# The bias of the exponential stages: on VectorE instead of in a TensorE product

## What was changed

The product of a matrix of ones with the bias row, which opened the bank of h, is gone. The bias row is loaded into all 128 partitions (`row`), and VectorE forms z = row * (sum of weights) + context out of the context's bank, in one operation. The statistics of the layer norm and ScalarE's scale and shift read z in place of the bank. The bank is free for the next context when z and the sum of weights have been read.

```diff
+        z = sb("z", [128, 2, D])
+        row = sb("row", [128, D])
...
+                sp.dma_start(row[:, :], core.bias_in[bias:bias + 1].to_broadcast([128, D])).then_inc(core.sem("row"), 16)
...
                         pe.wait_ge(S("h_lo"), T("h_lo", K, c - 2))
-                        pe.wait_ge(S("t"), T("t", K, c - 3))
+                        pe.wait_ge(S("rsum"), T("rsum", K, c - 3))
+                        pe.wait_ge(S("z"), T("z", K, c - 3))
...
                         pe.wait_ge(S("h_lo"), T("h_lo", K, c - 1))
-                        pe.matmul(bH[:, 0:D], core.ones[:, :], core.bias[:, bias], start=True, stop=False)
                         for kt in range(KT):
                             last = mm3(pe, bH[:, 0:D], [xh[:, kt], xl[:, kt]], [wh[:, 2, kt], wl[:, 2, kt]],
-                                       False, kt == KT - 1)
+                                       kt == 0, kt == KT - 1)
...
                         act.wait_ge(S("nq"), T("nq", K, c - 2))
-                        act.activation(t[:, c % 2], bC[:, 0:D], ACT.Identity, bias=col(c, NQ), scale=col(c, Q))\
+                        act.activation(t[:, c % 2], z[:, c % 2], ACT.Identity, bias=col(c, NQ), scale=col(c, Q))\
                             .then_inc(S("t"), 1)
...
             def _(dve):
+                dve.wait_ge(core.sem("row"), 16 * (n - 1))
...
                         dve.wait_ge(S("ctx"), T("ctx", K, c - 2))
-                        dve.bn_stats(col(c, ST, 6), bC[:, 0:D]).then_inc(S("bn"), 1)
+                        dve.wait_ge(S("t"), T("t", K, c - 4))
+                        dve.scalar_tensor_tensor(z[:, c % 2], row[:, :], bC[:, D:D + 1], bC[:, 0:D], op0=ALU.mult,
+                                                 op1=ALU.add).then_inc(S("z"), 1)
+                        dve.wait_ge(S("z"), T("z", K, c - 2))
+                        dve.bn_stats(col(c, ST, 6), z[:, c % 2]).then_inc(S("bn"), 1)
```

## What the kernel has to compute

```python
for l in range(L):                                    # L = 2
    m_left = jnp.einsum('bsh,oh->bso', h, W_left[l])
    m_right = jnp.einsum('bsh,oh->bso', h, W_right[l])
    u_left = jnp.einsum('bih,bjh->bij', h, m_left) / temper
    u_right = jnp.einsum('bih,bjh->bij', h, m_right) / temper
    u = u_left * adj_tri + u_left * diag_mask + u_right * jnp.swapaxes(adj_tri, 1, 2)
    delta_exp_u = jnp.exp(u) * adj
    attention = delta_exp_u / (jnp.sum(delta_exp_u, axis=2, keepdims=True) + 1e-10)
    h_lin = jnp.einsum('bsh,oh->bso', h, W_lin[l]) + b_lin[l]
    ctx = jnp.matmul(attention, h_lin)
    h = jax.nn.relu(_layer_norm(ctx, ln_a[l], ln_b[l]))
```

## Where the time went without the edit

| | before |
|---|---|
| time, median of 3 runs | 3183.91 us (3183.53 to 3184.43) |
| the profiled execution | 3184.81 us, span 3182.7 us |
| PE busy | 3016.2 us (95%) |
| DVE busy | 2213.9 us (70%) |
| ACT busy | 1802.5 us (57%) |
| POOL busy | 1956.3 us (61%) |
| PE, 1250 to 1600 us (first exponential stage) | busy 350.00 of 350, granted clock 1.00 |
| DVE, 1250 to 1600 us | busy 229.54 of 350 |
| PE, 1900 to 2160 us (second exponential stage) | busy 256.16 of 260, granted clock 0.99 |
| DVE, 1900 to 2160 us | busy 193.82 of 260 |
| the bias product in these stages (L661) | x128, median 338 ns |

### One profiled run, no edit

The page is one execution under the profiler, slowest core; times in us unless marked ns, Lnnn a source line. Parts: engine busy times, 40 slices in busy tenths (PEclk is TensorE's granted clock), DMA queues, the critical chain, the costliest instruction groups (busy, mean ns, idle before and its releaser), DMA issues. The chain is left out here.

```text
span 3182.7 us, 75526 instructions
## 1 busy us (share of the span) xinstructions
PE 3016.2 (95%) x22592; PEld 2937.7 (92%) x22592; DVE 2213.9 (70%) x6921; ACT 1802.5 (57%) x4952; POOL 1956.3 (61%) x2914
## 2 busy tenths in 40 slices
PE   8999995999999997999996999996999997999998
PEld 8999994999999987999996999996999997999997
DVE  6777774777777774666664777775666665777776
ACT  5555554877887773444442555553555554555555
POOL 4666664788888883555563666664444444566665
PEclk9999997999999998999998999998999998999999
DMA  4332222222222212222212332322221121222222
GB/s 158 90 91 88 88 80 67 62 62 66 66 63 60 66 44 78 67 66 63 67 51 83 97 92 91 94 85 73 64 63 60 61 63 61 80 88 87 88 91 65
DMA packets 205726, 241.12 MB, mean 76 GB/s; under 512 B 22850, under 2 KB 203074, under 8 KB 205506
## 3 DMA queue, kind: packets, MB, share of 16 engines
q1 hardware_dynamic: 205636, 239.99, 24.6%
HBM read 164.40 MB, written 75.50 MB: 75 GB/s over the span
## 5 line engine op out<-in xcount | busy, mean ns | idle before, releaser
L241 PE MATMUL bank<-w_hi,xTh 128*128 128x384 f32 x2304 | 777.4, 337 | 0.0
L242 PE MATMUL bank<-w_lo,xTh 128*128 128x384 f32 x2304 | 776.6, 337 | 0.0
L243 PE MATMUL bank<-w_hi,xTl 128*128 128x384 f32 x2304 | 774.8, 336 | 0.0
L241 PE MATMUL bank<-xTh,w_hi 128*128 128x256 f32 x1728 | 502.4, 291 | 2.1 <-DVE xTl L1133 1.2
L243 PE MATMUL bank<-xTh,w_lo 128*128 128x256 f32 x1728 | 491.6, 284 | 0.0
L242 PE MATMUL bank<-xTl,w_hi 128*128 128x256 f32 x1728 | 491.5, 284 | 0.0
L241 PEld LDWEIGHTS bank<-w_hi,xTh 128*128 128x128 f32 x2304 | 436.4, 189 | 0.0
L242 PEld LDWEIGHTS bank<-w_lo,xTh 128*128 128x128 f32 x2304 | 434.3, 188 | 0.0
L243 PEld LDWEIGHTS bank<-w_hi,xTl 128*128 128x128 f32 x2304 | 434.0, 188 | 0.0
L1054 ACT ACTIVATE e<-a,hs 128x128 f32<-128x128 f32 x768 | 298.0, 393 | 114.1 <-DVE hs L1147 114.1
L241 PEld LDWEIGHTS bank<-xTh,w_hi 128*128 128x128 f32 x1728 | 334.3, 193 | 2.9 <-DVE xTl L1133 2.5
(11 more groups left out here) (166 smaller groups left out, 8286.9 us busy)
## 6 DMA issues: line engine op xcount, KB each, us to landing
x<-scratch SPq DMA_DIRECT2D x320, 192.0 KB, 2.4
scratch<-o SPq DMA_DIRECT2D x192, 192.0 KB, 1.9
res<-scratch SPq DMA_DIRECT2D x192, 192.0 KB, 2.4
adj<-adj SPq DMA_DIRECT2D x384, 64.0 KB, 2.0
scratch<-y SPq DMA_DIRECT2D x128, 192.0 KB, 1.9
x<-x SPq DMA_DIRECT2D x64, 192.0 KB, 2.5
res<-x SPq DMA_DIRECT2D x64, 192.0 KB, 2.3
out<-o SPq DMA_DIRECT2D x64, 192.0 KB, 1.9
```

Of the source, the lines that this page charges most:

```text
L241: pe.matmul(out, lhs[0], rhs[0], start=first, stop=False)
L242: pe.matmul(out, lhs[0], rhs[1], start=False, stop=False)
L243: return pe.matmul(out, lhs[1], rhs[0], start=False, stop=last)
```

## Timing with the edit

The edit cost 0.89% of the run time.

The changed kernel takes 3212.39 us (3211.41 to 3214.99, four runs) against 3184.17 us of the kernel before: the ratio is 1.0089, 95% interval 1.0072 to 1.0107. The change costs 28 us. The profiled execution took 3211.41 us, with a span of 3209.7 us.

What follows compares the result with a forecast made beforehand. TensorE bounds both exponential stages before; VectorE's serial chain was to take over. Losses of 5 us (first stage) and 33 us (second), together 38 less a few at the ends, gave 3219 us, range 3190 to 3240.

Steps and rivals of the forecast that it cites:

- The slot saved on TensorE is lost: In both exponential stages, VectorE's chain takes over the pair's length, so removing TensorE's product of ones with bias saves nothing.
- the step that put it at up to 23 us for 128 tiles: On TensorE, the removed product costs one slot of 0.18 us per tile, at most 23 us, all on the path.
- the way to the faster side, 3161 us: Waits inside VectorE's chain absorb the passes and TensorE stays the bound, keeping all its saved slots: 3161 us; faster 0.14.
- VectorE's slack per pair is its idle time before the third low part of g: Two VectorE passes, 1.4 us per pair, exceed slack of 1.25 and 0.36 us: 5 us first stage, 33 us second.
- the copy of h stands behind t: In odd tiles, statistics lead through GpSimd's sigma, scale and ScalarE's t to the copy, for which VectorE waits 1.12 us.
- the chain runs as drawn: VectorE's serial chain runs from the even tile's low part of xT to the pair's third low part of g.
- Less a few for pairs at the ends: A few us come off the 38 us, for pairs at the ends where the chain is not yet binding.

## Looking back

### Why the prediction was right, and where it was not

Forecast were 3219 us, between 3190 and 3240, slower at 77%, against 3184.17 us before. Measured were 3212.39 us, which is slower clear of the noise (ratio 1.0089, 1.0072 to 1.0107). Lengths of a pair of tiles are distances between ScalarE's first copies of g, as means of 27 pairs in the middle of a stage: 14.03 us in the first exponential stage and 14.14 us in the second before, 14.20 and 14.69 us after. The product is TensorE's product of ones with the bias row, the pass VectorE's new operation that forms z. The other names: g are the pair's products with the left and right weights, whose last low part VectorE forms before TensorE can compute the scores; u is VectorE's sum of the two masked scores w; t is the layer norm's output, which GpSimd then multiplies by the gain and adds the shift to; y is what VectorE makes of t.

**The main cause: VectorE's two new passes per pair lengthen a serial loop, and that loop now sets the length of a pair; TensorE, the bound before, waits for it.** Without product and pass the kernel took 3170.34 us; with the pass alone added, and no product, 3212.39. The pass, with the load of its row and the new release of the bank, costs 42 us, and the removed product gives back 13. TensorE's waits for the low part of g went from 3.7 to 51.1 us on its weight loads. In the first stage the loop closes through GpSimd: without GpSimd's addition of the shift, and with every pass in place, the pair is 13.77 us, which is its length without any pass.

**"The slot saved on TensorE is lost": right.** With the product put back beside the pass, pairs stayed at 14.20 and 14.69 us. The slot was worth less than reckoned even by itself: the step that put it at up to 23 us for 128 tiles measured 13.4 us, since in even tiles the product had been covering the time until the third low part of g was there. So the way to the faster side, 3161 us, was not open even to a kernel without the pass.

**"VectorE's slack per pair is its idle time before the third low part of g, 1.25 us in the first exponential stage and 0.36 us in the second, and two passes go into it": right as a rule, with errors of size.** With the pass in even tiles only, the first stage stayed at TensorE's 13.78 us and the second grew to 14.22. With two passes the first grew by 0.18 us over before (4.8 us over 27 pairs), forecast 0.15. The second grew by 0.56 us, forecast 1.04, and the 0.48 us between them are nearly all in the traces. A pass is 0.64 us from its start to the next, not 0.7, which is 0.12 us. The slack was 0.40 us in the mean and not the 0.36 of the one row, which is 0.04. Another 0.22 us came back from y, the sum of t and the residual: in one tile of each pair it took 0.76 us before and 0.54 after, since it had been held by GpSimd, and in the shifted order no longer is. VectorE and GpSimd of the kernel before, in the second stage:

```profile
1948.31 0.46 POOL L743 TENSOR_TENSOR mask<-adjT,lowtri 128x128 f32<-128x128 f32 x1
...
1948.42 0.76 DVE L813 SCALAR_TENSOR_TENSOR y<-t,res 128x384 f32<-128x384 f32 x1
```

and of the changed kernel, at the same place of the pair:

```profile
1965.31 0.46 POOL L746 TENSOR_TENSOR mask<-adjT,lowtri 128x128 f32<-128x128 f32 x1
...
1966.07 0.54 DVE L821 SCALAR_TENSOR_TENSOR y<-t,res 128x384 f32<-128x384 f32 x1
```

The way from the third low part of g through TensorE back to the low part of xT got shorter too, from 3.16 to 3.06 us. Before, TensorE was still busy with h when that part was done, at 1943.51 + 0.69 = 1944.20, and began the scores 0.24 us later:

```profile
1944.44 0.28 PE L241 MATMUL bank<-gh,xTh 128*128 128x256 f32 x1
```

In the changed kernel it stands waiting and begins 0.05 us after the part is done (1961.31 after 1961.26). These 0.10 us count as well, and u, 0.03 us longer in one tile, takes some back. About 0.03 us per pair stay open.

**The step that failed: "the copy of h stands behind t", as the link through which the chain runs, in the first exponential stage.** With the copy put before t the kernel still took 3208.07 us, and the first stage's pair did not move from 14.20. The link that binds there is another: scale, ScalarE's t, GpSimd's product with the gain and its addition of the shift, and then VectorE's u, which in all the middle pairs ended 0.14 to 0.16 us after GpSimd's addition. Timelines of the changed kernel in the first exponential stage, one round of this loop:

```profile
1405.17 0.71 ACT L718 ACTIVATE t<-z,sm 128x384 f32<-128x384 f32 x1 [0.79 <-DVE sm L854]
...
1405.95 1.02 POOL L765 TENSOR_TENSOR t<-t,gain 128x384 f32<-128x384 f32 x1 [1.23 <-ACT t L718]
1407.05 1.01 POOL L767 TENSOR_TENSOR t<-t,gain 128x384 f32<-128x384 f32 x1
...
1407.38 0.84 DVE L810 TENSOR_TENSOR u<-w 128x128 f32<-128x128 f32 x1
1408.13 0.61 DVE L786 SCALAR_TENSOR_TENSOR z<-row,bank 128x384 f32<-128x384 f32 x1
1408.78 0.56 DVE L789 BATCH_NORM_STATS2 sm<-z 128x6 f32<-128x384 f32 x1
...
1410.10 0.55 POOL L752 TENSOR_TENSOR sm<-sm,scalars 128x1 f32<-128x1 f32 x1
1410.62 0.46 POOL L755 TENSOR_TENSOR eTl<-ea,eTh 128x128 fp32r<-128x128 f32 x1
...
1410.76 0.34 DVE L846 SCALAR_TENSOR_TENSOR sm<-sm 128x1 f32<-128x1 f32 x1 [0.83 <-POOL sm L752]
...
1411.52 0.71 ACT L718 ACTIVATE t<-z,sm 128x384 f32<-128x384 f32 x1 [1.25 <-DVE sm L854]
...
1413.40 1.01 POOL L767 TENSOR_TENSOR t<-t,gain 128x384 f32<-128x384 f32 x1
...
1414.12 0.45 DVE L810 TENSOR_TENSOR u<-w 128x128 f32<-128x128 f32 x1
1414.48 0.68 DVE L799 TENSOR_TENSOR gl<-bank,gh 128x512 fp32r<-128x512 f32 x1
```

Both u end 0.16 us after GpSimd's addition (1408.22 after 1408.06, 1414.57 after 1414.41), and the new pass of either tile stands between such a u and the next scale. No instruction of this loop waits for TensorE. With GpSimd's addition left out, u fell to 0.29 us, the pair to TensorE's 13.77 us, and the time to 3191.78 us, all VectorE passes in place. The first step of the scale on VectorE (L846), on the same loop, is lengthened in the same way: 0.34 us beside GpSimd's low part of e, which ends at 1411.08, and 0.15 us where GpSimd is idle.

So the forecast of the first stage came near by errors that cancelled. The two passes took 1.28 us and not 1.4, which leaves only 0.04 us over the mean slack. In one tile of each pair u grew from 0.44 to 0.83 us, which the prediction did not have, and y shrank from 0.56 to 0.34 us, which it did not have either. In the second stage the chain runs as drawn, through TensorE's scores, the transposes and the copy of h; there the new order of ScalarE was worth 0.44 us per pair (14.52 to 14.08) once GpSimd's addition was gone, and 0.10 us while it was there.

**"Less a few for pairs at the ends": wrong in sign.** Outside the 27 pairs per stage the changed kernel lost another 6.6 us, and the five other pairs of each stage, at the growth of the middle ones, would make only 3.7 of it. 2.5 us lie in the passage from the first exponential stage to the second (46.14 to 48.63 us between two first copies of g). The row's load ahead of the first tiles, the longer way through the last tiles, and the pass itself all act there; they were not told apart. So that the whole came within 7 us of the forecast is partly luck: the second stage was put some 15 us too high, and the ends some 8 us too low.

**A reading by busy time alone would have gone wrong.** The Trainium skill, "Perfetto Trace Analysis", section "Identifying the Most-Contended Engine", says to find the engine with the highest occupancy, to judge TensorE by the busy share of its weight loads and not of its matmuls, and to optimize the engine so found first. TensorE's weight loads are busy for 92% of the span before and 91% after, VectorE for 70% and 72%; the change took work from the first to the second and lost 28 us. The same page's section "Optimization Strategy" says to look for the gaps between an engine's slices and for the semaphores that block them. That reading finds TensorE's new waits for the low part of g, 51.1 us, but it does not find GpSimd's hold on u, which leaves no gap and has no semaphore.

### What to carry to other kernels

An engine that is 70% busy has room only where its idle time isn't part of a loop: before work is moved there, follow each idle stretch to what ends it, and count as slack only those whose end does not depend on what this engine itself did earlier in the same round. Reckon the work freed on the bound engine slot by slot as well, since some slots hide a round trip through other engines (13 us were to be had of 23). And where a chain has no semaphore to explain it, lay VectorE's operations that read SBUF alone beside GpSimd's: a duration that varies between instances of the same instruction can be a wait, as u's here (0.29 to 0.84 us).

### What the runs showed of the hardware

VectorE's operations with two inputs in SBUF, and one kind with a single input there, were held while an operation of GpSimd ran. u (128x128, w and w) took 0.29 us alone and, in the middle of the stages, up to 0.85 us beside GpSimd. In the kernel before and in the changed one alike, 123 of its 128 instances began while an operation of GpSimd ran, and every one of them ended 0.14 to 0.16 us after that operation; one of before:

```profile
1404.73 1.01 POOL L764 TENSOR_TENSOR t<-t,gain 128x384 f32<-128x384 f32 x1
...
1405.45 0.43 DVE L802 TENSOR_TENSOR u<-w 128x128 f32<-128x128 f32 x1
```

The second stage's y (128x384, t and residual) ended 0.41 us after it, three times as many elements, and the step of the scale (128x1) 0.01 to 0.02 us after it. So the hold is at the start, and the data then streams at its own pace. The first stage's y has only one input, t, and was held too: it took 0.56 us beside a mask product and 0.35 us alone:

```profile
1406.17 0.46 POOL L743 TENSOR_TENSOR mask<-adjT,lowtri 128x128 f32<-128x128 f32 x1
...
1406.29 0.56 DVE L817 TENSOR_SCALAR y<-t 128x384 f32<-128x384 f32 x1
```

z, with one input in SBUF and the rest in the bank, kept to 0.604 to 0.620 us over all 128 instances, beside GpSimd or not, and so did the statistics of z, whose one input lies in SBUF (0.56 us). The Trainium skill, "GPSIMD Engine Reference", section "Specifications", lists GpSimd's interfaces to SBUF as shared with VectorE, with contention for VectorE instructions that have two SBUF inputs or run in a mode that uses two ports. The rows of u, of the second stage's y and of z agree with the first of these; which mode the first stage's y ran in no row shows.

Such a hold lasts as long as what is left of GpSimd's operation, so a long one matters most. While GpSimd splits the next stage's weights, VectorE's product of 128x128 in the weights of the context, 0.25 us at its shortest, took 2.61 us, in the kernel before:

```profile
2148.99 2.99 POOL L128 TENSOR_TENSOR w_lo<-w_raw,w_hi 128x1152 fp32r<-128x1152 f32 x1 [1.01 <-ACT w_hi L124]
...
2149.52 2.61 DVE L776 TENSOR_TENSOR ea<-e,adjT 128x128 f32<-128x128 f32 x1
```
